# Normalized 2-D cosine transform: two statistics batches of four groups, a chain in five steps, single first loads

### Which function is being tuned?

```python
def reference(x):                       # x: (16, 256, 128, 128) f32
    g = x.reshape(B, 32, 8, H, W)
    m = mean(g, axis=(2, 3, 4)); s = var(g, axis=(2, 3, 4))
    v = ((g - m) / sqrt(s + 1e-5)).reshape(x.shape)
    y = einsum('bchw,vw->bchv', v, Wx)
    return x + einsum('bchv,kh->bckv', y, Wy)
```

### What does the change do?

The first two statistics batches have four groups each, all others eight, and the first three chains have places of their own (`FIRST_CHAINS`, `QUICK_PLACES`, `FIRST_STATS`, `FIRST_ROOTS`, and TensorE's opening written out). All other chains take five group steps instead of eight and start five groups ahead of their batch, so that statistics are 13 groups ahead instead of 16. The results of four batches are kept (`RATES`) instead of two. Groups 0 to 3 are loaded one by one, each with its own semaphore; other loads stay pairs.

```diff
-CHAIN_PLACES = {(0, 0): [0], (1, 1): [1], (1, 2): [2], (2, 0): [3], (2, 1): [4], (4, 0): [5], (4, 1): [6], (4, 2): [7],
-                (5, 0): [8], (6, 1): [9], (6, 2): [10], (7, 0): [11, 12], (7, 1): [13], (7, 2): [14]}
-TOTAL_PLACES = (2, 4)
-ROOT_PLACE = 6
-CHAIN_AHEAD = BATCH
+FIRST_BATCHES = (BATCH // 2, BATCH // 2)
+FIRST_CHAINS = (-4, 0, 5)
+QUICK_PLACES = {(0, 2): [0], (1, 0): [1, 2, 3, 4], (1, 2): [5, 6, 7, 8], (2, 0): [9], (2, 1): [10, 11, 12, 13, 14]}
+CHAIN_PLACES = {(0, 2): [0], (1, 1): [1, 2], (1, 2): [3, 4], (2, 1): [5, 6, 7, 8], (3, 1): [9], (3, 2): [10, 11, 12],
+                (4, 0): [13, 14]}
+FIRST_STATS = {-4: (0, 4), -3: (4, 5), -2: (5, 6), -1: (6, 6), 0: (6, 8), 1: (8, 9), 2: (9, 11), 3: (11, 13), 4: (13, 15),
+               5: (15, 17), 6: (17, 18), 7: (18, 20), 8: (20, 22), 9: (22, 23), 10: (23, 24)}
+TOTAL_PLACES = (2, 3)
+ROOT_PLACE = 4
+FIRST_ROOTS = (0, 3, 8)
+CHAIN_AHEAD = 5
 STATS_AHEAD = CHAIN_AHEAD + BATCH
+SINGLE_LOADS = 4
 CHAIN = 15
+RATES = 4
...
+        def arrival(g):
+            if g < SINGLE_LOADS:
+                return first_loaded[g], 16
+            s = slot(g)
+            return loaded[s // PAIR], (turn(g) + (1 if s >= SINGLE_LOADS else 0)) * 16
...
+            for g in range(SINGLE_LOADS):
+                load_one(g)
+            for g in range(SINGLE_LOADS - LOAD_AHEAD, groups + RESIDUAL_LAG):
                 step(g)
...
             def chain_at(g, place):
-                batch_start, slots = chain_batch(g)
-                for step in CHAIN_PLACES.get((slots, place), ()):
-                    if inside(batch_start):
-                        stats_chain(batch_start, step)
+                for m in range(len(FIRST_CHAINS)):
+                    for step in QUICK_PLACES.get((g - FIRST_CHAINS[m], place), ()):
+                        stats_chain(m, step)
+                for past in range(CHAIN_AHEAD):
+                    m = chain_starting.get(g - past)
+                    if m is not None:
+                        for step in CHAIN_PLACES.get((past, place), ()):
+                            stats_chain(m, step)
...
-                if inside(g + STATS_AHEAD):
-                    group_stats(g + STATS_AHEAD)
+                for ahead in range(*FIRST_STATS.get(g, (g + STATS_AHEAD, g + STATS_AHEAD + 1))):
+                    if inside(ahead):
+                        group_stats(ahead)
...
-            for g in range(-STATS_AHEAD, groups + RESIDUAL_LAG):
+            for g in range(FIRST_CHAINS[0], groups + RESIDUAL_LAG):
                 step(g)
...
+            for g in range(groups):
+                if g in FIRST_ROOTS:
+                    take_root(FIRST_ROOTS.index(g))
+                m = chain_starting.get(g - ROOT_PLACE)
+                if m is not None:
+                    take_root(m)
+                copy_t(g)
...
-            for g in range(-STATS_AHEAD, groups + RESIDUAL_LAG):
+            stage1(0)
+            total_means(0)
+            total_spreads(0)
+            stage1(1)
+            stage1(2)
+            total_means(1)
+            stage2(0)
+            total_spreads(1)
+            for g in range(3, 7):
+                step(g)
+            stage1(7)
+            total_means(2)
+            stage2(5)
+            total_spreads(2)
+            for g in range(8, groups + RESIDUAL_LAG):
                 step(g)
```

More of the change, by code:

```diff
@@ L77, in build @@
     assert groups % RING == 0
+    sizes = [*FIRST_BATCHES, *[BATCH] * ((groups - sum(FIRST_BATCHES)) // BATCH)]
+    assert sum(sizes) == groups
+    starts = [sum(sizes[:m]) for m in range(len(sizes))]
+    batch_of = [m for m in range(len(sizes)) for _ in range(sizes[m])]
     pairs_in = x.rearrange("b (q c) h w -> (b q) h c w", c=PAIR * IMAGES)
@@ L109, in build @@
         root = sbuf("root", [P, 2, BATCH], F32)
-        inverse = sbuf("inverse", [P, 2, 2, BATCH], F32)
-        undo = sbuf("undo", [P, 2, BATCH], F32)
-        dc_shift = sbuf("dc_shift", [P, 2, BATCH], F32)
+        inverse = sbuf("inverse", [P, RATES, 2, BATCH], F32)
+        undo = sbuf("undo", [P, RATES, BATCH], F32)
+        dc_shift = sbuf("dc_shift", [P, RATES, BATCH], F32)
         t_ps = [psum(f"t_ps{i}", [P, BANK]) for i in range(T_BANKS)]
@@ L120, in build @@
         stored = [sem(f"stored{i}") for i in range(RING // PAIR)]
+        first_loaded = [sem(f"first_loaded{i}") for i in range(SINGLE_LOADS)]
         dct_loaded = sem("dct_loaded")
@@ L146, in turn, with place_in_batch, chain_first @@
             return g // RING
-        def chain_batch(g):
-            return (g + CHAIN_AHEAD) // BATCH * BATCH, (g + CHAIN_AHEAD) % BATCH
+        def arrival(g):
[3 more added lines that the diff above has]
+            return loaded[s // PAIR], (turn(g) + (1 if s >= SINGLE_LOADS else 0)) * 16
+        def place_in_batch(g):
+            m = batch_of[g]
+            return m, m % RATES, g - starts[m]
+        def chain_first(m):
+            return FIRST_CHAINS[m] if m < len(FIRST_CHAINS) else starts[m] - CHAIN_AHEAD
+        chain_starting = {chain_first(m): m for m in range(len(FIRST_CHAINS), len(sizes))}
         @block.sync
@@ L176, in step, with load_one @@
                         load(ahead)
+            def load_one(g):
+                first = g % PAIR * IMAGES
+                sp.dma_start(
+                    x_ring[:, slot(g), :].rearrange("p (i w) -> p i w", w=P),
+                    pairs_in[g // PAIR][:, first:first + IMAGES, :],
+                ).then_inc(first_loaded[g], 16)
             sp.dma_start(dct[:, :], dct_t).then_inc(dct_loaded, 16)
-            for g in range(-LOAD_AHEAD, groups + RESIDUAL_LAG):
+            for g in range(SINGLE_LOADS):
+                load_one(g)
+            for g in range(SINGLE_LOADS - LOAD_AHEAD, groups + RESIDUAL_LAG):
                 step(g)
@@ L186, in group_stats @@
             def group_stats(g):
[L187 to L191, removed]
+                s, (m, _, i) = slot(g), place_in_batch(g)
+                dve.wait_ge(*arrival(g))
+                if i == 0 and m >= 2:
+                    dve.wait_ge(chain_done, (m - 2) * CHAIN + 5)
+                into = part_stats[:, m % 2, i, :, :].rearrange("p (c e) k -> p c (e k)", c=2)
                 for c in range(2):
@@ L194, in group_stats, with stats_chain @@
                 last.then_inc(bn_done, 1)
[L196 to L199, removed]
+            def stats_chain(batch, step):
+                b, n = batch % RATES, sizes[batch]
+                kept = part_stats[:, batch % 2, 0:n, :, :]
                 if step == 0:
-                    dve.wait_ge(bn_done, g + BATCH)
+                    dve.wait_ge(bn_done, starts[batch] + n)
                 else:
@@ L204, in stats_chain @@
                 if step == 0:
-                    last = nc.vector.tensor_reduce(sum_of_means[:, :], kept[:, :, :, 1], AXIS_X, ALU.add)
+                    last = nc.vector.tensor_reduce(sum_of_means[:, 0:n], kept[:, :, :, 1], AXIS_X, ALU.add)
                 elif step in (1, 2):
@@ L209, in stats_chain @@
                     last = nc.vector.scalar_tensor_tensor(
-                        out=dev_ps if step == 1 else deviation[:, :, :], scalar=-1.0 / (P * parts),
-                        in0=total_of_means.unsqueeze(2).broadcast_to([P, BATCH, parts]), in1=kept[:, :, :, 1],
+                        out=dev_ps[:, 0:n, :] if step == 1 else deviation[:, 0:n, :], scalar=-1.0 / (P * parts),
+                        in0=total_of_means[:, 0:n].unsqueeze(2).broadcast_to([P, n, parts]), in1=kept[:, :, :, 1],
                         op0=ALU.mult, op1=ALU.add)
@@ L214, in stats_chain @@
                     last = nc.vector.scalar_tensor_tensor(
-                        out=kept[:, :, :, 0], in0=dev_ps, scalar=float(COLS // parts),
-                        in1=deviation[:, :, :], op0=ALU.mult, op1=ALU.mult)
+                        out=kept[:, :, :, 0], in0=dev_ps[:, 0:n, :], scalar=float(COLS // parts),
+                        in1=deviation[:, 0:n, :], op0=ALU.mult, op1=ALU.mult)
                 elif step == 4:
-                    last = nc.vector.tensor_reduce(sum_of_spreads[:, :], kept[:, :, :, 0:3:2], AXIS_XY, ALU.add)
+                    last = nc.vector.tensor_reduce(sum_of_spreads[:, 0:n], kept[:, :, :, 0:3:2], AXIS_XY, ALU.add)
@@ L219, in stats_chain @@
                 elif step == 5:
                     dve.wait_ge(totalled, batch * 2 + 2)
-                    last = nc.vector.tensor_scalar(var[:, 0, :], total_of_spreads,
+                    last = nc.vector.tensor_scalar(var[:, 0, 0:n], total_of_spreads[:, 0:n],
                                                    1.0 / (P * COLS), EPS, ALU.mult, ALU.add)
                 elif step == 6:
-                    last = nc.vector.tensor_scalar(mean[:, :], total_of_means,
+                    last = nc.vector.tensor_scalar(mean[:, 0:n], total_of_means[:, 0:n],
@@ L225, in stats_chain @@
                                                    1.0 / (P * parts * T_GAIN), None, ALU.mult)
```

(86 more changed lines are left out.)

### What did one profiled run look like?

How to read it: one execution, slowest core, us unless ns; L and a number is a source line. 1 busy time by engine, 2 the same in 40 slices (tenths; PEclk the granted TensorE clock), 3 DMA queues, 4 the chain that set the end, 5 groups by cost and what they waited for, 6 DMA issues and landing times.

```text
span 1709.1 us, 50403 instructions
## 1 busy us (share of the span) xinstructions
PE 1665.4 (97%) x20736; PEld 1656.8 (97%) x20736; DVE 1372.4 (80%) x2498; ACT 1246.4 (73%) x2113; POOL 1139.6 (67%) x773
## 2 busy tenths in 40 slices
PE   3999999999999999999999999999999999999996
PEld 3999999999999999999999999999999999999996
DVE  5888888888888888888888887788778888788763
ACT  2777777777777777777777777777777777777774
POOL 1666666666666666666666666766666666666665
PEclk9999999999999999999999999999999999999999
DMA  9999999999999999999999999999999999999996
GB/s 271 287 316 323 327 327 321 322 317 316 321 325 328 311 321 317 324 323 326 319 321 327 324 322 313 320 327 329 316 321 326 328 328 322 323 324 331 321 285 191
DMA packets 663924, 540.20 MB, mean 316 GB/s; under 512 B 8208, under 2 KB 532624, under 8 KB 663696
## 3 DMA queue, kind: packets, MB, share of 16 engines
q1 hardware_dynamic: 663696, 536.97, 105.2%
HBM read 268.50 MB, written 268.44 MB: 314 GB/s over the span
## 4 chain that ended last, share of the span: by engine, by line
PE 90%; DMA 4%; SPq 2%; DVE 2%; ACT 1%; POOL 1%; issue 1%; POOLq 0%; ACTq 0%
PE t_ps L359 51%; PE y_ps L373 12%; PE y_ps L376 12%; PE y_ps L375 12%; DMA x_ring<-x_dram 4%; PE chain_ps L381 1%; SPq L157 1%; DVE part_stats L193 1%; POOL tl L330 1%; DVE x_ring L262 1%; ACT th L306 1%; ACT t_sb L306 0%; SPq L165 0%; POOL x_ring L340 0%; DVE sum_of_spreads L218 0%
## 5 line engine op out<-in xcount | busy, mean ns | idle before, releaser
L330 POOL TENSOR_TENSOR tl<-t_sb,th 128x1024 f16<-128x1024 f32 x512 | 1094.1, 2137 | 556.4 <-ACT t_sb L306 550.2
L359 PE MATMUL t_ps<-dct,x_ring 128*128 128x128 f32 x8192 | 1034.3, 280 | 3.1 <-ACT t_sb L306 3.1
L306 ACT ACTIVATE th<-t_ps,inverse 128x512 f16<-128x512 f32 x1024 | 705.2, 689 | 374.1 <-PE t_ps L359 370.9
L359 PEld LDWEIGHTS t_ps<-dct,x_ring 128*128 128x128 f32 x8192 | 959.7, 193 | 4.0 <-ACT t_sb L306 4.0
L262 DVE SCALAR_TENSOR_TENSOR x_ring<-y_ps,undo,x_ring 128x1024 f32<-128x1024 f32 x512 | 654.7, 1279 | 163.0 <-PE y_ps L376 159.4
L193 DVE BATCH_NORM_STATS2 part_stats<-x_ring 128x6 f32<-128x512 f32 x1024 | 653.0, 680 | 151.6 <-DMA x_ring<-x_dram 151.6
L373 PE MATMUL y_ps<-dh,th 128*128 128x128 f16 x4096 | 713.0, 219 | 1.4 <-DVE x_ring L262 1.4
L375 PE MATMUL y_ps<-dl,th 128*128 128x128 f16 x4096 | 713.0, 219 | 0.0
L376 PE MATMUL y_ps<-dh,tl 128*128 128x128 f16 x4096 | 712.9, 219 | 0.0
L306 ACT ACTIVATE t_sb<-t_ps,inverse 128x512 f32<-128x512 f32 x1024 | 706.6, 690 | 0.0
L375 PEld LDWEIGHTS y_ps<-dl,th 128*128 128x128 f16 x4096 | 401.0, 98 | 6.0
(11 more groups left out here) (20 smaller groups left out, 131.1 us busy)
## 6 DMA issues: line engine op xcount, KB each, us to landing
out_dram<-x_ring SPq DMA_DIRECT2D x256, 1024.0 KB, 9.3
x_ring<-x_dram SPq DMA_DIRECT2D x256, 0.5 KB, 9.7
dct<-dct_dram SPq DMA_DIRECT2D x1, 64.0 KB, 1.9
```

Source lines behind the costliest of these rows:

```text
L306: last = nc.scalar.activation(into, t, ACT.Identity, scale=inverse[:, b, 1, s % BATCH:s % BATCH + 1])
L330: nc.gpsimd.tensor_tensor(tl[:, g % SPLIT_RING, :], t_sb[:, g % T_RING, :], th[:, g % SPLIT_RING, :], ALU.subtract).then_inc(tl_done, 1)
L359: last = nc.tensor.matmul(t_ps[n % T_BANKS][:, i % (BANK // P) * P:(i % (BANK // P) + 1) * P], x_ring[:, s, i * P:(i + 1) * P], dct[:, :], ...
```

### How long did it take before?

| | before |
|---|---|
| time, median of 3 runs (lowest, highest) | 1712.19 us (1710.8, 1715.28) |
| profiled execution: time, span | 1710.83 us, 1709.1 us |
| busy TensorE / VectorE / ScalarE / GpSimd | 97% / 80% / 73% / 67% |
| granted TensorE clock, mean | 0.996 |
| one VectorE residual (128 x 1024), line 262 | 1.279 us |
| one VectorE statistics instruction (128 x 512, two per group), line 193 | 0.680 us |
| traffic over the span | 314 GB/s |

### What happened to the run time?

Faster: a run takes 0.58% less time than it did.

| | before | after |
|---|---|---|
| time, median of 8 runs (lowest, highest) | 1712.63 us (1707.78, 1718.18) | 1703.05 us (1699.84, 1707.07) |
| ratio, 95% interval | 1 | 0.9942 (0.9927 to 0.9957) |
| profiled execution: time, span | 1710.83, 1709.1 us | 1706.90, 1705.1 us |
| busy TensorE / VectorE | 97% / 80% | 98% / 82% |

The change makes the kernel 0.58% faster: the medians lie 9.6 us apart. The times after lie in two clusters, four of eight from 1699.8 to 1700.7 us and four from 1705.4 to 1707.1 us, and the profiled execution is of the upper one. So the two profiles differ by only 4 us in span, and these profiles alone would understate the change.

The account below looks back on a forecast made before the run. The prediction took TensorE to set the time in the steady stretch, transfers close behind, and the start as removable: 1712.2 - 14.9 (start) + 4.0 (3.5 stall, 0.5 totals in line), loads balancing, = 1701.3 us, range 1696 to 1709.

Parts of the forecast that it names:

- The start: Opening of the kernel: second product at about 25.6 us instead of 40.47, 14.9 us gained, all on the path.
- first scaled copy: Opening, before TensorE's second product: first copy at about 17.5 us instead of 32.33, the second product 8.1 us later.
- four groups suffice in place of eight: Loads at the opening: only four groups must land first, by about 11.3 us.
- VectorE catching up: VectorE makes statistics of groups 8 to 23 beside the first nine residuals, about 37 us against 32: 3.5 us of stall.
- the sums taken in line: Totals that TensorE takes in line: 0.5 us added.
- the way to the other side: Five-step chain meets sums and root too early: 62 batches stall TensorE 0.3 us each, ending near 1720; slower: chance 0.06.
- Late loads: TensorE comes four groups earlier, but statistics 13 instead of 16 groups ahead tolerate loads 9.6 us later: about balances.

### Why was the prediction right?

The forecast was 1701.3 us (1696 to 1709) with 0.83 for faster by over 0.3%; measured were 1703.05 us and 0.58% faster. The main cause of the gain is the earlier start. TensorE's second product (stage 2) begins 16.6 us earlier (23.83 us, 40.47 before), and 11.6 us of that are left once the start is over, when VectorE adds the input to group 12 (its residual). The slower pace of the new chain takes 4.6 us of it back over the run.

**The start, forecast as 14.9 us gained: right, a little small, 16.6 us.** The forecast of ScalarE's first scaled copy, 17.5 us, was met (17.51). From there the second product came after 6.3 us and not 8.1; why isn't shown. The forecast's reason, that four groups suffice in place of eight, is the smaller part of it. With the five-step chain alone in the old kernel the second product began 5.8 us earlier, and the lead at group 12 was 6.1 us. With the single loads and the quick first chain as well, but still a first batch of eight, it began 9.8 us earlier, and the lead was 10.0 us (single loads and quick chain weren't taken apart). The two small batches bring the second product forward by another 6.9 us, but add only the last 1.6 us to the lead.

**VectorE catching up, forecast as 3.5 us of stall and 0.5 us for the sums taken in line: right in mechanism, measured about 5.1 us (16.6 us of lead less 11.6 left, unrounded).** VectorE ran without a gap from 27.2 to 42.5 us, through residuals and the statistics of groups 9 to 16, and TensorE stood 2.46 us for it at the third batch's first sum over partitions (`total`), and 0.80 us at the next batch's at 62.9 us. The rest of the 5.1 us doesn't show as a wait. With a first batch of eight both waits were gone: the second product came 6.9 us later, and group 12 only 1.6 us later.

**The pace, left out of the sum: the step that was missing.** The forecast named the chain in five steps, meeting its sums too early, only as the way to the other side, at 0.3 us per batch and 19 us in all. It does happen, at a quarter of that price and at the second of the two sums alone: 16 groups take 51.922 us instead of 51.773, which is 0.074 us per batch and 4.6 us over 62 batches. VectorE ends the operand of that sum 0.06 us before TensorE starts the sum, the same 0.06 us as where TensorE stood idle for an operand in the start. So TensorE is waiting for it, although the profile shows no idle time. With the two steps that make it moved ahead of one group's statistics the pace was 51.77 us again and the kernel took 1695.4 us, 11.3 us less than before on the same chip: just the start's lead, with nothing lost to the pace. On that chip lead and pace give the time of two further kernels to within 0.6 us: the five-step chain alone in the old kernel took 1705.0 us, 1.7 us less than before (6.1 - 4.6 = 1.5), and the change with a first batch of eight took 1701.9 us, 4.8 us less (10.0 - 4.6 = 5.4).

**Late loads, forecast to balance: they move the result by some microseconds from run to run; whether they balance isn't shown.** Start and pace give 11.6 - 4.6 = 7.0 us; when both kernels were run again, their lowest times lay 7.6 us apart and their medians 10.8. The measured 9.6 us have 2.6 us more. I put these down to late loads, which the kernel before, taking statistics 16 instead of 13 groups ahead, would suffer more often: its times spread over 10 us. With 16 further loads of 0.5 MB that nothing reads in both kernels the change was 14.7 us faster, against the 10.8 without them, which points the same way but isn't clear of the intervals; and in the profiled executions of these two kernels both lost the same, about 26 us. The profiled pair of before and after speaks against it too. There the kernel before lost its first time to late loads after group 280 and the change only after group 344, but by the end the change had lost 7.3 us and the kernel before 3.9 (groups 280 to 511 took 754.2 and 748.8 us; other kernels at the same two paces, without late loads, took 746.9 and 744.9). So this part is argued, not shown.

**The number is closer than the sum deserved.** Forecast were 14.9 - 4.0 = 10.9 us of gain, and 9.6 were measured. The 4.6 us of the pace were missing from the sum; 0.7 us more left of the start and 2.6 us that no run explains made up for most of it. That was luck.

### What carries over to other kernels?

A faster start is worth what is left of it once the lead has settled: compare the two traces there (here at group 12), not at the first product. Work that the old start did while nothing else could run must be done later, and the engine that does it then sets the pace for a while. When a chain between engines is made shorter, look at how long before its use each operand is ready. Here an operand that ended 0.06 us before its use, the time of the hand-over itself, cost 0.074 us at every turn, and an order of steps that made it a microsecond cost nothing.

### What did the hardware show?

The busy time of TensorE doesn't show the slower pace: from 300 to 900 us it reads 600.00 of 600 us both after the change and with the second total's operand made earlier, though the one needs 51.92 us for 16 groups and the other 51.77. What shows it is the total's own duration (a median of 266 ns for its records against 242), the time from the matmul before it to the one behind it (0.33 us against 0.25), and the count of residuals over a long stretch.

The transfers run close to what they can do. At 51.92 us for 16 groups, each 0.52 MB in and as much out, the kernel needs 323 GB/s, and at 51.77 us 324. Over 300 to 900 us the profiled change moved 321 GB/s, fell behind and later waited for loads; the kernel with the earlier operand moved 325 GB/s, and there VectorE never waited for loads after the start. What sets this rate in an execution isn't shown. Only 1.6% more traffic cost the kernel before 31 us. The Trainium skill, in "DMA: Bandwidth & Descriptors", section Specifications, gives an HBM limit of about 358 GB/s per core; no slice of these profiles passes 332.
